# An eight-core attention and low-rank feed-forward kernel: the low-rank weights prepared in pieces of one bank, in a new order of the last iterations

## The chip, the cores and the metric

The kernel runs on all 8 cores of one Trainium2 chip. Each pair of cores has one of the four sequences. The metric is the time on the device of the slowest core, in microseconds (us), as the median of several runs.

## The reference, cut to what matters

```python
x = x + LN(attn_stack(LN(x)))       # 6 layers, D=128, 16 heads of 8, LENGTH cut in blocks
x = x + LN(ffn_stack(LN(x)))        # 3 blocks, quantised weights with a low-rank part

# one layer of attn_stack, out = [tokens, 128]
q, k, v = out @ Wq + bq, out @ Wk + bk, out @ Wv + bv
Qp, Kp  = phi(q, omega), phi(k, omega)              # exp features, 16 a head
a   = causal linear attention of Qp, Kp, v, in chunks of 128, with a running state
h1  = LN(out + a @ Wo + bo) * g1 + be1
out = LN(h1 + relu(h1 @ W1 + bf1) @ W2 + bf2) * g2 + be2

# one block of ffn_stack, weights w = (q/7.5 - 1) * scale, lora: la [32,128], lb [128,32]
y = gelu(LN(h @ w0.T + bias0 + (h @ la0.T) @ lb0.T) * g + b)
h = h + y @ w1.T + bias1 + (y @ la1.T) @ lb1.T
```

## The kernel before

A core computes one half of a sequence's output (four halves of sequences are "late" ones). Its 1024 tokens are four blocks of 256 tokens (two chunks of 128), and six layers of four blocks give 24 tasks `t`. In the last layer the first two blocks, `P0` and `P1`, are needed only for keys, values and the state; the last two, `O0` and `O1`, are computed in full. The four blocks of the layer ahead are `L0` to `L3`. Sequences of calls are written out by hand for each engine (PE, ACT, DVE, POOL, SP) and the engines meet at semaphores only. `layers(it)` is one steady iteration, in which several tasks overlap; `end()` is a list of its own for each engine, from the attention of `L2` on.

All eight PSUM banks (512 floats a partition) are in use. The table `END` gives each step of each task its bank and the order in which banks are filled. `claim` waits until the step that held the bank before has been read, `fill` counts a bank as filled, `emptied` waits until it has been read. Steps by name: `KP`, `QP` project keys and queries (`project`, `project_low`), `LQK` is `logits`, `KT` `keys_by_token`, `VP` `values`, `KV` `key_values`, `SC0`, `SC1` `scores`, `AVM` the attention sums (`attend_chunks`, `attend_state`), `T`, `AT`, `WO` the attention's output, `HT`, `XD` transposes of the normed tokens, `W1a`, `W1b`, `W2` the feed-forward products.

The feed-forward stack comes last, on 256 tokens twice (`p` = 0, 1). Its six effective 128x128 weights (`w_eff`) are prepared during the last iterations: DVE turns integers into floats (`dequantise`) and multiplies by the scales (`scale_weights`); PE transposes `lora_b` by rank (`lora_b_by_rank`, six transposes into banks 0 and 1), and adds for each weight the product of the two low-rank factors to the transposed base (`lora_weights(n)`, four and two weights, banks 0 and 1, 2 matmuls a weight); `second_weight_rows` makes two of them untransposed; `folded_weights` multiplies pairs of weights, so that a block's first product can be taken straight from the gelu of the block before; ACT copies every piece from its bank to SBUF.

After that PE writes eight bias rows into the banks of the feed-forward stack (`add_row`, a matmul of the identity with a broadcast row, 256 columns). `banks_free(p)` stands ahead of the rows: it waits for four banks of the attention stack and for the folded weights. The tail then alternates `h_feat` (transposes of the normed tokens), `lora_first`, `normed_feat`, `lora_folded`, `lora_second`, `add_h`, `add_second` for p = 0 and 1, with statistics and normalising on DVE, `rstd` (a power) on POOL and gelu on ACT.

After each layer's second norm POOL builds `x_tok` (`x_tokens(t)`, two tensor operations): the tokens to which the next layer's attention output is added (`attention_sum`). For `L0` and `L1` nobody adds to them, since `P0` and `P1` have no attention output.

Of the kernel before, what the change touches and what calls it, by code (L numbers as in the profile page):

```python
# [25 lines left out]
QBLK = 3  # L26
# [21 lines left out]
END = [("AVM", L2, (4, 5)), ("HT", L1, (6,)), ("KT", L3, (7,)), ("T", L2, (4,)), ("SC0", L3, (0, 1, 2, 3)),   # L48
       ("XD", L0, (6,)), ("AT", L2, (4,)), ("W1a", L1, (5,)), ("W1b", L1, (7,)), ("WO", L2, (4,)), 
       ("KP", P0, (6,)), ("SC1", L3, (0, 1, 2, 3)), ("W2", L1, (7,)), ("AVM", L3, (4, 5)), ("KV", L3, (6,)),   # L50
       ("LQK", P0, (2, 3)), ("T", L3, (6,)), ("HT", L2, (4,)), ("VP", P0, (7,)), ("AT", L3, (5,)), 
       ("XD", L1, (6,)), ("W1b", L2, (4,)), ("WO", L3, (5,)), ("KT", P0, (7,)), ("W1a", L2, (5,)), 
       ("KP", P1, (6,)), ("W2", L2, (7,)), ("HT", L3, (4,)), ("KV", P0, (6,)), ("W1b", L3, (5,)), 
       ("W1a", L3, (4,)), ("LQK", P1, (2, 3)), ("W2", L3, (5,)), ("XD", L2, (7,)), ("KT", P1, (6,)), 
       ("QP", O0, (4,)), ("KP", O0, (7,)), ("VP", P1, (6,)), ("XD", L3, (7,)), ("LQK", O0, (0, 1, 2, 3)), 
       ("VP", O0, (7,)), ("QP", O1, (5,)), ("KP", O1, (6,)), ("KV", P1, (7,)), ("SC0", O0, (0, 1, 2, 3)), 
       ("KT", O0, (7,)), ("LQK", O1, (4, 5, 6, 7)), ("SC1", O0, (0, 1, 2, 3)), ("AVM", O0, (4, 5)), 
       ("KV", O0, (6,)), ("SC0", O1, (0, 1, 2, 3)), ("VP", O1, (6,)), ("T", O0, (5,)), ("SC1", O1, (0, 1, 2, 3)), 
       ("AT", O0, (5,)), ("KT", O1, (7,)), ("WO", O0, (6,)), ("AVM", O1, (4, 5)), ("KV", O1, (7,)), 
       ("T", O1, (4,)), ("HT", O0, (7,)), ("AT", O1, (6,)), ("W1b", O0, (5,)), ("WO", O1, (4,)),   # L60
       ("W1a", O0, (6,)), ("W2", O0, (7,)), ("HT", O1, (4,)), ("W1b", O1, (5,)), ("W1a", O1, (6,)), 
       ("W2", O1, (5,))]
# [5 lines left out]
WEIGHT_ROWS_BANK, FOLDED_BANK = 0, 1  # L68
# [17 lines left out]
def nth(t):  # L86

    return sum(full_task(u) for u in range(t + 1))

# [18 lines left out]
def banks_of(step, t):  # L108

    if step == "LQK" and t in PREFIX:  # L110
        return BANKS[step][KEYS_BANK:]
    return END_BANKS.get((step, t), BANKS[step])
# [51 lines left out]
def sandwich(nc, gate, x, w_attn, w_ffn, layer_rows, tables, omega, q_int, q_scales_b, lora_a, q_bias, out):  # L164
# [8 lines left out]
    with ctx:  # L173
# [80 lines left out]
        LBT = sb("lora_b_by_rank", [32, NW, D])  # L254
# [47 lines left out]
        def rank_bank(w):  # L302

            return P[0:32, w // 4, D * (w % 4):D * (w % 4) + D]

        def weight_bank(w):

            return P[:, w // 4, D * (w % 4):D * (w % 4) + D]
# [32 lines left out]
        dq_step = sem("dequantised"); lb_full = sem("lora_b_full"); lb_ready = sem("lora_b_ready")  # L341
        we_full = [sem("w_eff_full_first"), sem("w_eff_full_last")]; we_ready = [sem("w_eff_ready_first"), sem("w_eff_ready_last")]
        wr_full = sem("w_eff_rows_full"); wr_ready = sem("w_eff_rows_ready")
        wm_full = sem("w_eff_folded_full"); wm_ready = sem("w_eff_folded_ready")
# [79 lines left out]
        with nc.Block() as block:  # L424
# [35 lines left out]
            def _(pe):  # L460
# [287 lines left out]
                def lora_b_by_rank():  # L748
                    pe.wait_ge(q_in, 48)
                    pe.wait_ge(scores_masked, 4 * nth(O1) - 1)  # L750
                    for w in range(NW):
                        ins = nc.tensor.transpose(rank_bank(w), LB[:, w, :], IDN[:, :])
                    ins.then_inc(lb_full, 1)

                def lora_weights(n):

                    if n == 0:
                        pe.wait_ge(wr_ready, 1)
# [7 lines left out]
                def second_weight_rows():  # L766

                    pe.wait_ge(dq_step, 2)
                    pe.wait_ge(lb_ready, 1)
                    for k in range(QBLK - 1):  # L770
                        w, bank = 2 * k + 1, P[:, WEIGHT_ROWS_BANK, D * k:D * k + D]
                        nc.tensor.matmul(bank, IDN[:, :], QW[:, w, :], start=True, stop=False)
                        ins = nc.tensor.matmul(bank, LBT[:, w, :], LA[:, w, :], start=False, stop=True)
                    ins.then_inc(wr_full, 1)

                def folded_weights():

                    pe.wait_ge(wr_ready, 1)
                    for n in range(2):
                        pe.wait_ge(we_ready[n], 1)  # L780
                    for k in range(QBLK - 1):
                        ins = nc.tensor.matmul(P[:, FOLDED_BANK, D * k:D * k + D], WR[:, k, :], WE[:, 2 * k + 2, :],
                                               start=True, stop=True)
                    ins.then_inc(wm_full, 1)
# [17 lines left out]
                def add_row(what, row, p):  # L802

                    first = what[1] == 0 or what == SUM
                    nc.tensor.matmul(by_chunk(q_half(what, p)), IDN[:, :], row.unsqueeze(1).to_broadcast([128, CPT, D]),  # L805
                                     start=first, stop=False, skip_group_check=True)

                def lora_first(k, p):
# [3 lines left out]
                    for s in range(CPT):  # L812
                        chunk = slice(CH * s, CH * s + CH)
                        ins = nc.tensor.matmul(q_half(L_1[k], p)[:, chunk], HF[:, k % 2, p, chunk], WE[:, 2 * k, :],
# [4 lines left out]
                def lora_folded(k, p):  # L819

                    pe.wait_ge(gelu_done[p], k + 1)
                    for s in range(CPT):
# [12 lines left out]
                def lora_second(k, p):  # L835

                    nc.tensor.matmul(q_half(H_T, p), WE[:, 2 * k + 1, :], GF[:, k % 2, p, :], start=False, stop=True,
# [20 lines left out]
                def end():  # L858
# [3 lines left out]
                    h1_by_feature(L1)  # L862
                    keys_by_token(L3)
                    attention_by_token(L2)
                    scores(L3, 0)
                    x_by_feature(L0)
                    attention_by_feature(L2)
                    first_product(L1, "W1a", (0, 1))
                    first_product(L1, "W1b", (2, 3))
                    out_projection(L2)  # L870
                    first_product_low(L1, "W1b", (2, 3))
                    first_product_low(L1, "W1a", (0, 1))
# [1108 lines left out]
```

## Time and profile before

| what | us |
|---|---|
| median of 3 runs (lowest to highest) | 347.11 (346.73 to 347.42) |
| the profiled execution's own time | 348.92 |
| its span, first to last instruction, slowest core | 347.2 |
| spans of the 8 cores | 344.0 to 347.2 |
| PE busy | 322.9 (93%) |
| DVE, ACT, POOL busy | 249.4, 217.1, 157.8 |

PE is TensorE's matmuls, PEld its weight loads, DVE VectorE, ACT ScalarE, POOL GpSimd, SP the engine that issues most DMAs. A group of instructions has a line of the kernel, an engine, an operation, and the tiles it writes and reads; `banks` is PSUM. A 128x128 product in f32 shows as two matmul records. PEclk is the granted TensorE clock as a share of 2.4 GHz: 0.50 is 1.2 GHz. "idle before <-releaser" says how long the engine stood before an instruction and what let it go.

### The profile page before, as it was taken

What the parts mean: (1) busy time and instruction counts of PE and PEld (TensorE: products, weight loads), DVE (VectorE), ACT (ScalarE), POOL (GpSimd) and SP (SyncE); (2) the same over time, 40 slices, a digit from 0 to 9 for tenths busy, and PEclk for the clock granted to TensorE, in tenths of its full rate; (3) what the DMA queues carried; (4) which work ended last, traced back from release to release, by engine and by line L of the source; (5) the groups of instructions that cost most, each with busy time, mean ns of one, the idle gap of its engine ahead of it and who ended that gap; (6) DMA issues with size and microseconds to landing.
All of it is one profiled execution on the core that took longest, in us unless ns stands there. A gap on an engine that the chain in (4) does not pass through costs nothing.

```text
span 347.2 us, 15251 instructions; the slowest of 8 cores (344.0 to 347.2 us)
## 1 busy us (share of the span) xinstructions
PE 322.9 (93%) x6411; PEld 270.6 (78%) x6411; DVE 249.4 (72%) x565; ACT 217.1 (63%) x463; POOL 157.8 (45%) x237
## 2 busy tenths in 40 slices
PE   7788999999999999999999999999999978898993
PEld 7666888888887888887888887888787855686683
DVE  6658678778777777885887886787796476748265
ACT  3545876776885777785687677668657673462141
POOL 4602546543754462573454475247457620253132
PEclk9999999999999999999999999999999998998799
DMA  7102200120101022001022001106000000000000
GB/s 166 52 17 79 65 5 2 34 62 24 44 4 34 2 64 65 3 2 34 4 63 64 3 3 34 34 33 171 13 4 2 3 2 2 4 2 0 1 3 30
DMA packets 4535, 10.67 MB, mean 31 GB/s; under 512 B 652, under 2 KB 2004, under 8 KB 4468
## 3 DMA queue, kind: packets, MB, share of 16 engines
q1 hardware_dynamic: 3936, 9.33, 9.3%
q8 instruction: 52, 0.85, 1.0%
q10 hardware_dynamic: 532, 0.37, 0.5%
q14 instruction: 15, 0.12, 0.1%
HBM read 9.44 MB, written 0.26 MB: 28 GB/s over the span
## 4 chain that ended last, share of the span: by engine, by line
PE 84%; issue 5%; DVE 4%; POOL 3%; ACT 3%; POOLq 0%; DVEq 0%; ACTq 0%
PE banks L512 11%; PE banks L661 11%; PE banks L483 10%; PE banks L583 7%; PE banks L598 7%; PE banks L641 6%; PE banks L591 6%; PE banks L532 4%; PE banks L648 3%; PE banks L607 3%; PE banks L616 3%; PE banks L560 2%; PE banks L548 2%; PE banks L805 2%; PE banks L565 1%
## 5 line engine op out<-in xcount | busy, mean ns | idle before, releaser
L1368 DVE TENSOR_TENSOR scores_masked<-banks,causal 128x1024 f32<-128x1024 f32 x88 | 103.6, 1220 | 25.1 <-PE banks L483 23.2
L1764 POOL TENSOR_TENSOR ln_rstd<-ln_var_eps,minus_half 128x2 f32<-128x2 f32 x22 | 15.4, 700 | 80.5 <-DVE ln_var_eps L1388 80.4
L512 PE MATMUL banks<-scores_masked,v_padded 128*32 128x128 f32 x1408 | 45.5, 274 | 3.5 <-issue 3.5
L483 PE MATMUL banks<-phi_q_by_parity,phi_k 32*64 32x128 f32 (+1 forms) x1408 | 42.2, 338 | 2.7 <-ACT phi_q L1054 1.1
L661 PE MATMUL banks<-w_ffn,ff_feat 128*128 128x128 f32 x352 | 43.9, 276 | 0.0
L512 PEld LDWEIGHTS banks<-scores_masked,v_padded 128*32 128x32 f32 x1408 | 38.3, 110 | 5.3 <-issue 5.1
L661 PEld LDWEIGHTS banks<-w_ffn,ff_feat 128*128 128x128 f32 x352 | 41.4, 191 | 0.8 <-ACT ff_feat L1119 0.4
L1119 ACT ACTIVATE ff_feat<-banks,tables_by_feature 128x256 f32<-128x256 f32 x88 | 36.8, 478 | 7.3 <-PE banks L648 5.8
L1037 ACT ACTIVATE lines_squares<-banks,b_qk 128x256 f32<-128x256 f32 x92 | 36.2, 476 | 6.8 <-PE banks L565 6.8
L483 PEld LDWEIGHTS banks<-phi_q_by_parity,phi_k 32*64 32x64 f32 x1408 | 28.1, 133 | 13.4 <-issue 3.9
L1054 ACT ACTIVATE phi_q<-banks 128x512 f32<-128x512 f32 x22 | 13.2, 598 | 37.6 <-PE banks L583 37.6
L1768 POOL TENSOR_TENSOR ln_rstd<-ln_var_eps,minus_half 128x2 f32<-128x2 f32 x22 | 15.4, 699 | 33.6 <-DVE ln_var_eps L1396 33.6
L1047 ACT ACTIVATE phi_q_by_parity<-banks,other_head_bias 128x512 f32<-128x512 f32 x44 | 30.1, 692 | 0.3 <-PE banks L583 0.3
L641 PE MATMUL banks<-h_feat_hi,w_hi 128*128 128x256 f32 x88 | 26.1, 321 | 0.0
L1787 POOL TENSOR_TENSOR x_feat_lo<-x_feat,x_feat_hi 128x256 fp32r<-128x256 f32 x24 | 17.7, 738 | 16.0 <-ACT x_feat L1091 14.4
L1792 POOL TENSOR_TENSOR h_feat_lo<-h_feat,h_feat_hi 128x256 fp32r<-128x256 f32 x22 | 16.5, 749 | 18.7 <-ACT h_feat L1103 18.7
L1080 ACT ACTIVATE attn_num_den<-banks,den_eps 128x512 f32<-128x512 f32 x22 | 15.1, 687 | 14.3 <-PE banks L532 13.2
L1415 DVE TENSOR_SCALAR x_normed_cur<-ln_in,ln_stats,ln_rstd 128x128 f32<-128x128 f32 x40 | 13.9, 389 | 13.9 <-POOL ln_rstd L1768 13.7
L1440 DVE SCALAR_TENSOR_TENSOR state<-banks,head_parity,state 128x32 f32<-128x32 f32 x84 | 17.2, 246 | 7.9 <-PE banks L548 5.7
L641 PE MATMUL banks<-h_feat_hi,w_lo 128*128 128x256 f32 x88 | 22.6, 280 | 0.0
L583 PE MATMUL banks<-lines_squares,w_lines 32*64 32x256 f32 x368 | 17.1, 410 | 3.8 <-ACT lines_squares L1037 1.4
L1087 ACT ACTIVATE attn_feat<-banks 128x256 f32<-128x256 f32 x22 | 8.5, 386 | 18.2 <-PE banks L598 18.0
(155 smaller groups left out, 741.3 us busy)
## 6 DMA issues: line engine op xcount, KB each, us to landing
w_ffn<-packed_w_ffn SPq DMA_DIRECT2D x6, 512.0 KB, 4.0
layer_rows<-packed_layer_rows SPq DMA_DIRECT2D x5, 512.0 KB, 3.7
w_attn<-packed_w_attn SPq DMA_DIRECT2D x5, 256.0 KB, 2.7
x_in_tok<-x SPq DMA_DIRECT2D x4, 128.0 KB, 5.3
q_int<-packed_q_int SPq DMA_DIRECT2D x1, 384.0 KB, 5.2
q_bias_rows<-packed_q_bias SPq DMA_DIRECT2D x1, 384.0 KB, 8.2
layer_rows<-packed_layer_rows SPq DMA_DIRECT2D x1, 320.0 KB, 6.5
out<-x_tok SPq DMA_DIRECT2D x2, 128.0 KB, 1.7
```

The lines of the kernel that those rows point to most:

```text
L483: return nc.tensor.matmul(P[where, g, CH * at:CH * at + CH * (halves.stop - halves.start)], k, q.rearrange("p h a i -> p (h a i)"), start= ...
L512: ins = nc.tensor.matmul(attn_bank(f)[to:to + 32, CH * s:CH * s + CH], VP[:, buf, s, 8 * f + 2 * g + par, :], SM[:, f, g, 1 - s, :, par, : ...
L583: ins = nc.tensor.matmul(logit_banks(t, keys)[to:to + 64, f, :], w.rearrange("p h c -> p (h c)"), QS[rg, t % 2, keys, what, :], start=(wha ...
L591: ins = nc.tensor.matmul(chunks(step, t)[:, s, :], feats[:, CH * s:CH * s + CH], w, start=True, stop=True)
L598: ins = nc.tensor.transpose(chunks(step, t)[:, s, :], tok[:, s, :], IDN[:, :])
L641: nc.tensor.matmul(half(step, t, i), w[:, l % 2, 128 * f:128 * f + 128], HFH[:, buf, :], start=(i == 0 and n == 0), stop=False, skip_group ...
L661: ins = nc.tensor.matmul(chunks("W2", t)[:, s, :], Y[:, t % 2, f, CH * s:CH * s + CH], WD[:, l, f, :], start=(first and s == 0 and f == ti ...
L1037: ins = nc.scalar.activation(QS[:, t % 2, n, what, :], half(step, t), function, bias=BQK[:, LAYERS * n + l:LAYERS * n + l + 1], scale=S_X)
L1047: return nc.scalar.activation(QE[:, t % 2, :, par, :].rearrange("p (f q) i -> p f q i", f=2), logit_banks(t, False).rearrange("p f (q i) - ...
L1119: ins = nc.scalar.activation(Y[:, t % 2, f, :], half(step, t, i), ACT.Relu, bias=column("bf1", t // NBLK * FT + f))
L1368: nc.vector.tensor_tensor(SM[:, f, 2 * pair:2 * pair + 2].rearrange("p g s h a i -> p g s (h a i)"), by_chunk_, MASK[:, :, :, :, :].rearra ...
L1787: nc.gpsimd.tensor_tensor(XL[:, t % 2, :], XT[:, t % NBLK, :], XH[:, t % 2, :].bitcast(F32), ALU.subtract).then_inc(xl_ready, 1)
```

## The change

- `END`, and `end()` on PE, ACT, DVE and POOL, are in a new order with other banks. Nothing of the steady iterations moves.
- The preparation of the low-rank weights is in pieces of two weights, each in one bank of its own turn, claimed, filled and drained by `END` like any step: `RANK` (bank 0), `WEFF0`, `WROWS`, `WFOLD` (bank 7), `WEFF1`, `WEFF2` (bank 6). `lora_b_by_rank` is two transposes of three weights' factors (96 partitions) in place of six, and ACT reads them in three copies of 32 partitions.
- `banks_free(p)` is gone. Each bias row has a `bank_free(p, bank)` of its own bank ahead of it, and no row waits for the folded weights. Three rows stand among the last attention and feed-forward steps, three behind `lora_weights(1)`, two after `lora_first(1, 0)`.
- `x_tokens(L0)` and `x_tokens(L1)` are dropped, and the counts of the waits on `xk_ready` and `gain_2` follow.
- DVE does `dequantise`, `scale_weights` and `second_biases` together, ahead of the feed-forward sum of `L3`; before, scaling stood behind the division of `O1`.

```diff
-                def banks_free(p):
-
-                    for bank in range(4 * p, 4 * p + 4):
-                        released(pe, bank, HELD_LAST[bank])
-                    pe.wait_ge(wm_ready, 1)
-                    pe.wait_ge(qb_in, 16)
-                    pe.wait_ge(qbs_ready, 1)
+                def bank_free(p, bank):
+
+                    released(pe, 4 * p + bank, HELD_LAST[4 * p + bank])
...
+                def lora_weights(k):
+
+                    step = f"WEFF{k}"
+                    claim(pe, step, O1)
                     pe.wait_ge(dq_step, 2)
-                    pe.wait_ge(lb_ready, 1)
-                    for w in range(4) if n == 0 else range(4, NW):
-                        nc.tensor.matmul(weight_bank(w), QW[:, w, :], IDN[:, :], start=True, stop=False)
-                        ins = nc.tensor.matmul(weight_bank(w), LA[:, w, :], LBT[:, w, :], start=False, stop=True)
-                    ins.then_inc(we_full[n], 1)
+                    emptied(pe, "RANK", O1)
+                    for i in range(2):
+                        w, to = 2 * k + i, pair_of_rows(step)[:, D * i:D * i + D]
+                        nc.tensor.matmul(to, QW[:, w, :], IDN[:, :], start=True, stop=False)
+                        ins = nc.tensor.matmul(to, LA[:, w, :], by_rank(w), start=False, stop=True)
+                    fill(step, O1, ins)
...
 # PE, end(), the last calls ahead of the tail
-                    lora_weights(1)
+                    lora_weights(0)
                     second_product(O1, "W1b", (2, 3))
                     second_product(O1, "W1a", (0, 1))
-                    lora_weights(0)
+                    second_weight_rows()
+                    lora_weights(1)
+                    bank_free(1, 1)
+                    add_row(L_1[0], QB[:, 0, :], 1)
+                    bank_free(0, 0)
+                    add_row(SUM, QBS[:, :], 0)
+                    bank_free(1, 0)
+                    add_row(SUM, QBS[:, :], 1)
+                    lora_weights(2)
+                    h_feat(0)
                     folded_weights()
-                    banks_free(0)
-                    add_row(L_1[1], QB[:, 2, :], 0)
-                    add_row(SUM, QBS[:, :], 0)
-                    banks_free(1)
-                    add_row(SUM, QBS[:, :], 1)
-                    add_row(L_1[0], QB[:, 0, :], 1)
-                    add_row(L_1[0], QB[:, 0, :], 0)
-                    h_feat(0)
-                    add_row(L_1[2], QB[:, 4, :], 0)
                     lora_first(0, 0)
```

PE's order in the program before, from the last weight of `lora_weights(0)` (`q_weights`, then `lora_a`) to the tail's first products (`x_normed`); the `w_eff,w_eff_rows` row is the folding, the `q_bias` rows are `add_row`, `x_tok` is `h_feat(0)`:

```order
L762 MATMUL banks<-identity,q_weights 128x128
L763 MATMUL banks<-lora_b_by_rank,lora_a 128x128
L782 MATMUL banks<-w_eff,w_eff_rows 128x128 x2
L805 MATMUL banks<-q_bias_rows,identity 128x256
L805 MATMUL banks<-q_bias_sum,identity 128x256 x2
L805 MATMUL banks<-q_bias_rows,identity 128x256 x2
L798 MATMUL banks<-identity,x_tok 128x128 x2
L805 MATMUL banks<-q_bias_rows,identity 128x256
L814 MATMUL banks<-w_eff,x_normed 128x128 x4
```

PE's order at the same place in the changed program, from the last piece of two weights (`lora_weights(2)`):

```order
L811 MATMUL banks<-q_bias_rows,identity 128x256
L811 MATMUL banks<-q_bias_sum,identity 128x256 x2
L770 MATMUL banks<-identity,q_weights 128x128
L771 MATMUL banks<-lora_b_by_rank,lora_a 128x128
L770 MATMUL banks<-identity,q_weights 128x128
L771 MATMUL banks<-lora_b_by_rank,lora_a 128x128
L802 MATMUL banks<-identity,x_tok 128x128 x2
L790 MATMUL banks<-w_eff,w_eff_rows 128x128 x2
L822 MATMUL banks<-w_eff,x_normed 128x128 x4
```

Three bias rows stand between the weights and `h_feat(0)` in place of five, and the folding stands behind `h_feat(0)`.

DVE's order in the program before, where the norm of `L3` (`x_normed_cur`) is followed by the values of `P1` and the integers' conversion:

```order
L1470 TENSOR_TENSOR ln_in<-banks,h_bias_tok 128x256
L1302 BN_STATS ln_stats<-ln_in 128x6
L1396 TENSOR_SCALAR ln_var_eps<-ln_stats 128x2
L1415 TENSOR_SCALAR x_normed_cur<-ln_in,ln_stats,ln_rstd 128x128 x2
L1454 TENSOR_TENSOR v_padded<-banks,layer_rows 128x16x2x8
L1604 TENSOR_TENSOR q_bias_first_two<-tables_by_feature 128x1
L1606 TENSOR_TENSOR q_bias_sum<-q_bias_rows 128x128
L1608 TENSOR_TENSOR q_bias_sum<-q_bias_sum,q_bias_rows 128x128
L1480 TENSOR_SCALAR q_weights<-q_int 128x768
```

DVE's order there in the changed program, from the state of `P0` (`head_parity`) to the norm of `L3`:

```order
L1456 SCALAR_TENSOR_TENSOR state<-banks,head_parity,state 128x2x16 x2
L1496 TENSOR_SCALAR q_weights<-q_int 128x768
L1502 TENSOR_TENSOR q_weights<-q_weights,q_scales_lora_b 128x768
L1620 TENSOR_TENSOR q_bias_first_two<-tables_by_feature 128x1
L1622 TENSOR_TENSOR q_bias_sum<-q_bias_rows 128x128
L1624 TENSOR_TENSOR q_bias_sum<-q_bias_sum,q_bias_rows 128x128
L1486 TENSOR_TENSOR ln_in<-banks,h_bias_tok 128x256
L1317 BN_STATS ln_stats<-ln_in 128x6
L1411 TENSOR_SCALAR ln_var_eps<-ln_stats 128x2
L1383 TENSOR_TENSOR scores_masked<-banks,causal 128x1024
L1431 TENSOR_SCALAR x_normed_cur<-ln_in,ln_stats,ln_rstd 128x128 x2
```

The five operations on the low-rank weights and biases stand ahead of the norm of `L3`, and one mask of `O0` does too.

## Rows read from the trace of the kernel before

**Rows 1.** The page's tenths of busy time and clock, 40 equal slices

```profile
PE   7788999999999999999999999999999978898993
PEclk9999999999999999999999999999999998998799
```

**Rows 2.** Spans and granted clocks of two cores

```profile
core 0: 345.2 us, clock 0.985
...
core 3: 347.2 us, clock 0.984
```

**Rows 3.** Core 3, stretches: engines' busy us, last the clock, DMA share, GB/s

```profile
285.00:290.00 5.00, 3.63 (x77) 2.55 (x81) 2.39 (x3) 2.24 (x4) 0.00 (x0) 0.66 0.00 0
...
315.00:320.00 5.00, 4.27 (x22) 3.02 (x20) 4.48 (x17) 0.60 (x1) 2.19 (x3) 0.92 0.00 0
320.00:325.00 5.00, 4.22 (x11) 3.38 (x11) 0.90 (x4) 0.38 (x1) 0.69 (x1) 0.50 0.01 2
```

**Rows 4.** Core 0, the same view, one stretch

```profile
285.00:290.00 5.00, 3.25 (x147) 2.95 (x138) 3.16 (x5) 2.24 (x4) 0.00 (x0) 1.00 0.01 3
```

**Rows 5.** Chain of waits: start, us, what; from the second product of `O1`

```profile
315.17 0.22 PE banks L762 x2
...
318.30 0.73 issue
319.04 1.04 PE banks L782 x4
320.10 0.39 ACT w_eff_folded L1144
...
320.84 4.61 PE banks L805 x10
325.45 0.79 PE banks L798 x4
...
326.71 0.73 PE banks L814 x4
```

**Rows 6.** Timeline, DVE: the normed tokens that `h_feat(0)` transposes

```profile
318.59 0.60 DVE L1557 TENSOR_SCALAR x_tok<-x_tok,out_norm_stats,out_norm_rstd 128x128 f32<-128x128 f32 x2
```

**Rows 7.** Timeline, PE: where it stood between 281 and 290

```profile
282.64 1.00 PE L483 MATMUL banks<-phi_q_by_parity,phi_k 32*64 32x256 f32 x32 [0.71 <-ACT phi_q_by_parity L1047]
...
285.22 1.16 PE L583 MATMUL banks<-lines_squares,w_lines 32*64 32x256 f32 x16 [0.99 <-ACT phi_k_tok L1071]
...
289.67 1.08 PE L512 MATMUL banks<-scores_masked,v_padded 128*32 128x128 f32 x32 [1.15 <-issue]
```

**Rows 8.** Chain of waits: what calls of PE last, and two checkpoints

```profile
255.45 0.83 PE banks L483 x32
...
269.63 0.89 PE banks L661 x8
...
299.70 0.93 PE banks L512 x32
300.63 0.68 PE banks L532 x32
```

**Rows 9.** Timeline, DVE and POOL: a pair of norm operations beside `x_tokens`, and one alone

```profile
267.52 0.73 POOL L1781 TENSOR_TENSOR x_tok<-x_normed_cur,layer_rows 128x256 f32<-128x256 f32 x1
267.59 1.54 DVE L1404 TENSOR_SCALAR h_normed<-ln_in,ln_stats,ln_rstd 128x128 f32<-128x128 f32 x2 [0.81 <-POOL ln_rstd L1764]
...
301.51 0.60 DVE L1404 TENSOR_SCALAR h_normed<-ln_in,ln_stats,ln_rstd 128x128 f32<-128x128 f32 x2 [0.47 <-POOL ln_rstd L1764]
```

**Rows 10.** Timeline, DVE: conversion and scaling of the quantised weights

```profile
280.00 1.09 DVE L1480 TENSOR_SCALAR q_weights<-q_int 128x768 f32<-128x768 int32 x1
...
303.57 0.97 DVE L1486 TENSOR_TENSOR q_weights<-q_weights,q_scales_lora_b 128x768 f32<-128x768 f32 x1
```

**Rows 11.** The page's group of the masks on DVE: busy us, mean ns

```profile
L1368 DVE TENSOR_TENSOR scores_masked<-banks,causal 128x1024 f32<-128x1024 f32 x88 | 103.6, 1220 | 25.1 <-PE banks L483 23.2
```

**Rows 12.** Timeline, PE: the six transposes by rank

```profile
301.16 0.83 PE L752 MATMUL banks<-identity,q_scales_lora_b 128*32 128x128 f32 x6
```

More of the change, by code:

```diff
@@ L88, in nth, with wanted, wanted_to @@
     return sum(full_task(u) for u in range(t + 1))
+def wanted(t):
+    return t < 0 or full_task(t + NBLK)
+def wanted_to(t):
+    return sum(wanted(u) for u in range(-NBLK, t + 1))
 def fed(t):
@@ L111, in banks_of @@
         return BANKS[step][KEYS_BANK:]
-    return END_BANKS.get((step, t), BANKS[step])
+    return END_BANKS[step, t] if (step, t) in END_BANKS else BANKS[step]
 def count_fills():
@@ L774, in second_weight_rows @@
-                    ins.then_inc(wr_full, 1)
+                        w, to = 2 * k + 1, pair_of_rows("WROWS")[:, D * k:D * k + D]
+                        nc.tensor.matmul(to, IDN[:, :], QW[:, w, :], start=True, stop=False)
+                        ins = nc.tensor.matmul(to, by_rank(w), LA[:, w, :], start=False, stop=True)
+                    fill("WROWS", O1, ins)
                 def folded_weights():
-                    pe.wait_ge(wr_ready, 1)
-                    for n in range(2):
-                        pe.wait_ge(we_ready[n], 1)
+                    claim(pe, "WFOLD", O1)
@@ L861, in end @@
                     attend_state(L2)
-                    h1_by_feature(L1)
+                    x_by_feature(L0)
                     keys_by_token(L3)
                     attention_by_token(L2)
+                    h1_by_feature(L1)
                     scores(L3, 0)
-                    x_by_feature(L0)
                     attention_by_feature(L2)
@@ L881, in end @@
                     attend_state(L3)
-                    logits(P0)
-                    attention_by_token(L3)
-                    h1_by_feature(L2)
-                    values(P0)
-                    attention_by_feature(L3)
-                    x_by_feature(L1)
-                    first_product(L2, "W1b", (2, 3))
-                    out_projection(L3)
-                    first_product_low(L2, "W1b", (2, 3))
-                    keys_by_token(P0)
-                    first_product(L2, "W1a", (0, 1))
@@ L913, in end @@
+                    second_product(L3, "W1a", (0, 1))
+                    scores(O0, 0)
+                    keys_by_token(O0)
+                    x_by_feature(L3)
                     values(P1)
-                    x_by_feature(L3)
-                    logits(O0)
-                    values(O0)
+                    scores(O0, 1)
+                    project(O1, "KP", D)
+                    project_low(O1, "KP", D)
                     project(O1, "QP", 0)
                     project_low(O1, "QP", 0)
-                    project(O1, "KP", D)
@@ L920, in end @@
-                    project_low(O1, "KP", D)
+                    values(O0)
+                    values(O1)
+                    logits(O1)
                     key_values(P1)
-                    scores(O0, 0)
-                    keys_by_token(O0)
-                    logits(O1)
-                    scores(O0, 1)
                     attend_chunks(O0, (0,))
                     key_values(O0)
+                    attend_chunks(O0, (1,))
                     scores(O1, 0)
-                    attend_chunks(O0, (1,))
+                    keys_by_token(O1)
@@ L930, in end @@
                     attend_state(O0)
-                    values(O1)
+                    key_values(O1)
                     attention_by_token(O0)
@@ L1268, in end @@
                     hidden_layer(O0, "W1a", (0, 1))
-                    second_weight_rows()
                     h1_hi(O1)
@@ L1273, in end @@
                     hidden_layer(O1, "W1a", (0, 1))
+                    lora_weights(0)
                     lora_weights(1)
-                    lora_weights(0)
+                    second_weight_rows()
+                    lora_weights(2)
+                    h_by_features(0)
                     folded_weights()
-                    h_by_features(0)
                     next_h(0, 0)
@@ L1668, in end @@
                     mask(O1, 0, 1)
-                    values(O1)
                     divide(O0)
@@ L1678, in end @@
                     divide(O1)
-                    scale_weights()
                     attention_sum(O1)
@@ L1819, in layers @@
                     if full_task(it - 3) and feeds(it - 3):
-                        x_tokens(it - 3)
+                        if wanted(it - 3):
+                            x_tokens(it - 3)
                         x_lo(it - 3)
```

291 lines of the change are left out of this document (152 added, 139 removed).

## The prediction

> **What bounds the kernel now.** I read the page's tenths of busy time first, then the cores, the stretches of the last 100 us, and the chain of waits there. PE is at nine tenths in nearly every slice until about 270 us, and then falls to seven and eight; the clock has its only low digit in the end part, in the fourth slice from the right [rows 1]. So PE sets the time, and there is something to win only where it stands or runs at 1.2 GHz, which is in the list `end()`: from some 247 us on. The change touches nothing before that.
>
> Three places in it matter.
>
> 1. *Ahead of the tail* [rows 5]. The second product of `O1` ends at 315.17. From there PE makes four weights (until 318.30, so 0.78 us a weight), waits 0.73 for ACT's copy, folds (1.04), waits for the copy of the fold (320.10), and then writes five bias rows in 4.61 us. `h_feat(0)` starts at 325.45 and `lora_first` at 326.71: 11.54 us after the second product. Yet the tokens that `h_feat(0)` transposes were ready at 318.59 + 0.60 = 319.19 [rows 6]. PE was 6.3 us late, with work of which only `w_eff` is needed that soon. The five rows took 0.92 us each because the clock was at 0.50, the 1.2 GHz level, from 320 on [rows 3]; at 2.4 GHz a row is half of it, 0.46.
>
> 2. *The middle, 281 to 290* [rows 7]. PE stood 0.71, 0.99 and 1.15 us for ACT's exponentials and the masks, and the clock of this core in 285 to 290 was 0.66 [rows 3]: 1.7 of these 5 us were lost where PE had work. Core 0, which ran the same program with its clock at 1.00 there [rows 4], has a span of 345.2 against 347.2 [rows 2]. So one such drop is worth up to 2 us, and it comes on some cores and not on others; the slowest core is one that has it.
>
> 3. *POOL's token sums.* A pair of norm operations on DVE takes 0.60 us alone, but 1.54 beside `x_tokens(L1)` on POOL [rows 9], and PE waited for that pair (the norm of `L3`, transposed by `h1_by_feature(L3)`).
>
> **The change, part by part.** I laid the calls of `end()` in the new order behind each other, each as long as in the trace (scores 0.83, half of the attention sums 0.93, half a second product 0.89, `attend_state` 0.68 [rows 8], a mask on DVE 1.22 [rows 11]), started each when its engine and its inputs were there, and compared four checkpoints.
>
> *Up to the second product of `L2` and the transposes of `L3`.* Before, this ends at 269.63 + 0.89 = 270.52 [rows 8]. In the new order the norm of `L2` stands ahead of the sums of `L1` on DVE, and that of `L3` no longer meets `x_tokens(L1)`, which is dropped: 0.94 us of the pair come back (1.54 - 0.60 [rows 9]). All together I get 269.4: **-1.1 us**. The other two dropped operations on POOL (`L0`) were waited for by nobody: nothing.
>
> The Trainium skill ("SBUF — State Buffer", section "Who interferes with whom") has DVE and GpSimd share a port pair that is locked for a whole instruction, also against a DVE operation with two SBUF inputs. This row agrees with it: 0.60 became 1.54.
>
> *From there to the end of `attend_state(O1)`.* Before: 270.52 to 300.63 + 0.68 = 301.31, so 30.8 us [rows 8]. In the new order the scores of `O0` and `O1` come earlier, with projections and values behind them as filling. But one new wait appears: on DVE, `dequantise` (1.09), `scale_weights` (0.97) [rows 10] and the bias sums (three small operations, together taken like one of these two, 1.1) now stand behind the state of `P0` and ahead of the sum and norm of `L3`. I have the state at 274.0 to 274.9, those until 278.1, sum and statistics until 279.2, one mask, and the norm at 281.0, while PE comes to `x_by_feature(L3)` at 279.35: it stands 1.6 us. Behind `x_by_feature(L3)` stand `values(P1)`, `scores(O0, 1)` and both projections of `O1`, so this wait is not covered. Later it waits 1.05 for the last masks of `O1`. I get 297.2, 27.8 us long, as long as the clock is full; since PE stands here about as before at 281 to 290, I expect a drop on the slowest core again and put in 1.4 us (between 0 as on core 0 and 2.0, the difference of the spans). **-3.0 + 1.4 = -1.6 us**.
>
> *To the second product of `O1`.* Before: 301.31 to 315.17, nearly without a gap. `second_weight_rows` moves behind it: -1.57 (2 x 0.78). Six transposes by rank, 0.83 [rows 12], become two: -0.55. Three bias rows come in: +1.38 (3 x 0.46). Two of the rows and the transposes lie in waits for ACT's and DVE's handling of `O1`'s attention, which before were partly empty: -0.4. ACT's three small copies of 0.4 in place of two lie ahead of the hidden layer of `O0`, where PE still has low products. **-1.1 us**.
>
> *To `lora_first`.* After the second product: rows of the second weights 1.57, `lora_weights(1)` 1.57, three bias rows 1.38, `lora_weights(2)` 1.57 = 6.09, then `h_feat(0)`, then 1.26 as before (325.45 to 326.71), in which the folding now lies for nothing: PE would wait there for ACT's copy of `h_feat(0)`. 7.35 in place of 11.54: **-4.2 us**. The tokens are ready 4.0 us after the second product as before (319.19 - 315.17), so they don't bind. No wait for the fold's copy is left on the path. The pieces share banks 6 and 7: `lora_weights(2)` must wait for the copy of `lora_weights(1)`, some 0.4 us on ACT, and the three bias rows between them (1.38) cover it; if not, up to 0.4.
>
> *The tail.* Before: 326.71 to 347.2, 20.5 us. One more bias row ahead of `h_feat(1)`, and ACT's copy of the fold ahead of the second block's input: up to +0.4 at its start; one row less later, -0.46. **0**.
>
> Sum: -1.1 - 1.6 - 1.1 - 4.2 = -8.0. I add 0.3 for handovers between engines that laying end to end leaves out: -7.7. Span 347.2 - 7.7 = 339.5. The execution profiled took 348.92 for it, 1.7 more; the median of the runs is 347.11, within 0.1 of the span. So 347.1 - 7.7 = **339.4 us**.
>
> **The rivals.**
>
> *The clock stays full in the middle.* For it: core 0 had it so before [rows 4], and the new order has more filling work between its waits. Against it: a wait of 1.6 in one piece. Then 339.4 - 1.4 = 338.0; if the norm of `L3` is earlier too, 336.4.
>
> *The gain ahead of the tail is all there is.* The waits in the middle are longer than laid out, since DVE and ACT are given more at once: if the middle gives 0 and the first part 0, -5.3 + 0.3 + 0.5 is 342.6. For it: the prediction of the middle rests on the longest chain of small steps. With a second clock drop in it, 344.
>
> *POOL in DVE's way, at a worse place.* `scale_weights` and the bias sums read two SBUF tiles each while POOL makes `x_tokens(L2)` and `h1_tokens(L3)` (four operations of 0.73). A pair beside such operations cost 0.94 more [rows 9]; once or twice that on DVE ahead of the norm of `L3` is 0.9 to 1.9 on PE's wait: 340.3 to 341.3. By the skill's page above a DVE operation with two SBUF inputs is blocked for the whole POOL operation, which would make this the case; the trace before has `scale_weights` at 0.97 [rows 10], no longer than its own length, so no run here shows it blocked.
>
> *Slower than before.* One mechanism: PE's wait for the norm of `L3`, with all of `scores(O0, 1)` and `O1` queued behind it. It decides from 1.6 + 7.7 = 9.3 us on. DVE's operations there sum to 3.2 us; each blocked by POOL for 1.5 us would add some 6. To reach 9.3 the low-rank weights' DMA would have to be late too, and it waits only for the state of `L1`, before `end()` begins. At 9.3 plus the clock's drop: 349.
>
> **How the numbers follow.** Chances: the forecast (338.7 to 340.2) 0.36; full clock in the middle (336 to 338.7) 0.22; POOL in the way (to 341.5) 0.15; only the tail's gain (to 344) 0.20; slower 0.04, the rest (about no change, several of these at once) 0.03. The range 336.0 to 343.8 takes in all but the last 15%. A measurement of this kernel tells 0.2% (0.7 us) from no change; nearly every case lies beyond it: faster 0.93, within 0.2% 0.03, slower 0.04.
>
> **What would show it.** In the changed profile: no stretch at half clock and no wait over 0.4 us between the second product of `O1` and `lora_first`, and 7 to 7.7 us between them; bias rows at 0.46 each; the folding directly behind `h_feat(0)`; the norm pair of `L3` (`h_normed`) at 0.6; a wait of 1 to 3 us at the transposes of `x_normed_cur` for `L3`, released by DVE. If PE instead waits ahead of `lora_weights(2)` for ACT, the pieces' shared bank is the fault; if the tail from `lora_first` is longer than 20.5, the order there is. The prediction is wrong if the middle loses what the tail gains.

## The result, and the profile after

| | before | after |
|---|---|---|
| median of 4 runs, us (lowest to highest) | 346.94 (346.73 to 347.42) | 342.55 (341.26 to 345.25) |
| ratio, 95% interval | | 0.987 (0.9844 to 0.9896) |
| the profiled execution's own time, and span of its slowest core | 348.92, 347.2 | 342.46, 340.7 |

4.4 us faster. The forecast was 7.7 us (339.4), with a range of 336.0 to 343.8. A second comparison gave 342.92 against 347.84, ratio 0.9858 (0.9825 to 0.9891); two of the eleven executions of the kernel before fell there in a slow state of the chip, at 387 us, and are left out.

PE is about as full as before, and the low digit of its clock is gone but for the last slice, where PE has little left; to compare with [rows 1]. The page's tenths of the changed kernel:

```profile
PE   7878999999999999999999999999999988899993
PEclk9999999999999999999999999999999999999997
```

Spans and clocks of two cores of the changed kernel, for [rows 2]:

```profile
core 2: 340.7 us, clock 0.995
core 3: 338.4 us, clock 0.996
```

Core 2 is the slowest; it is 2.3 us behind core 3 because it was already 2.2 us behind when it came to `end()` (its attention transposes of `L2` start at 251.46, those of core 3 at 249.23). That part is the same program in both kernels, and its length differs from core to core and execution to execution: 248.9 to 251.5 here, 250.3 to 251.6 before. So I compare by stages from there on: from PE's attention transposes of `L2` to the end of `attend_state(O1)` (the middle), to the end of the second product of `O1`, to the start of `lora_first`, and to the end of the span. Each is a difference of two rows of PE's timeline. On core 2 of the changed kernel they are these (transposes, `attend_state(O1)`, second product, `lora_first`):

```profile
251.46 0.63 PE L613 MATMUL banks<-identity,attn_num_den 128*128 128x128 f32 x4
...
298.70 0.67 PE L538 MATMUL banks<-phi_q,state 32*32 32x128 f32 x32
...
310.69 2.05 PE L667 MATMUL banks<-w_ffn,ff_feat 128*128 128x128 f32 x16
...
319.94 0.71 PE L822 MATMUL banks<-w_eff,x_normed 128*128 128x128 f32 x4
```

On core 3 of the kernel before, the transposes start at

```profile
251.29 0.63 PE L607 MATMUL banks<-identity,attn_num_den 128*128 128x128 f32 x4
```

The forecast and the measured difference (of core 2 after) stand in the last two columns:

| stage, us | before, core 0 | before, core 3 | after, eight cores | forecast against core 3 | measured against core 3 |
|---|---|---|---|---|---|
| middle | 48.72 | 49.94 | 47.4 to 47.9 | -2.7 | -2.0 |
| to the second product of `O1` | 13.94 | 13.94 | 13.35 | -1.1 | -0.6 |
| to `lora_first` | 11.44 | 11.54 | 7.20 | -4.2 | -4.3 |
| tail | 20.40 | 20.49 | 20.7 | 0 | +0.2 |
| sum | 94.50 | 95.91 | 88.6 to 89.2 | -8.0 (-7.7 with 0.3 for handovers) | -6.7 |

Against core 0, which had no clock drop in the middle, the sum is -5.3.

The stretches of [rows 3] in the changed kernel, core 2, with no half clock (columns as there):

```profile
285.00:290.00 5.00, 4.38 (x168) 3.61 (x171) 2.97 (x11) 3.31 (x8) 0.00 (x0) 1.00 0.02 3
315.00:320.00 5.00, 5.00 (x28) 3.98 (x27) 3.30 (x12) 1.43 (x4) 1.83 (x3) 1.00 0.01 2
320.00:325.00 5.00, 4.64 (x29) 3.79 (x29) 2.58 (x9) 2.06 (x5) 0.84 (x2) 1.00 0.00 0
```

The chain of waits after the second product, which ends at 312.74, for [rows 5]:

```profile
312.74 0.22 PE banks L780 x2
...
315.87 1.49 PE banks L811 x6
...
318.83 0.64 PE banks L802 x4
319.47 0.62 PE banks L790 x4
...
320.11 0.38 ACT w_eff_folded L1142
320.50 0.37 ACT x_normed L1216
...
320.92 0.71 PE banks L822 x4
```

Three bias rows (L811) take 1.49 us, 0.50 each, where five took 4.61. `h_feat(0)` (L802) follows the last weights at once, and the folding (L790) follows it while ACT copies what `h_feat(0)` made. There is no wait between the second product and `h_feat(0)`. The last rows show a new one: the second `lora_first` starts at 320.92 only, because ACT copies the folded weights ahead of the input it needs (`x_normed`, L1216).

PE's waits in the middle and ahead of the hidden layer of `O0`, for [rows 7]; in brackets how long PE stood, and what let it go:

```profile
281.42 0.44 PE L604 MATMUL banks<-identity,x_normed_cur 128*128 128x128 f32 x2 [1.21 <-DVE x_normed_cur L1431]
...
286.21 0.69 PE L589 MATMUL banks<-lines_squares,w_lines 32*64 32x256 f32 x16 [0.35 <-DVE scores_masked L1383]
...
297.69 1.08 PE L518 MATMUL banks<-scores_masked,v_padded 128*32 128x128 f32 x32 [0.39 <-DVE scores_masked L1383]
...
305.28 1.13 PE L667 MATMUL banks<-w_ffn,ff_feat 128*128 128x128 f32 x8 [0.35 <-ACT ff_feat L1136]
```

The wait for the norm of `L3` is there, 1.21 us. The second row is one that the forecast didn't have: the logits of `O1` now go to banks 0 to 3, behind the masks of `O0`'s second scores.

### The profile page after: what moved, and what is told of

Its sections match the earlier page's. It is cut to its first block, busy times and chain, and to the rows that moved or that the text cites. A ratio compares the mean times of both kernels' runs of the same rounds, so it can differ in the third digit from the quotient of the medians.

```text
span 340.7 us, 15257 instructions; the slowest of 8 cores (338.0 to 340.7 us)
## 1 busy us (share of the span) xinstructions
PE 319.9 (94%) x6407; PEld 268.0 (79%) x6407; DVE 244.6 (72%) x565; ACT 216.7 (64%) x465; POOL 155.0 (45%) x233
## 4 chain that ended last, share of the span: by engine, by line
PE 84%; issue 5%; DVE 4%; ACT 3%; POOL 3%; POOLq 0%; DVEq 0%; ACTq 0%
PE banks L667 12%; PE banks L518 11%; PE banks L489 11%; PE banks L604 7%; PE banks L589 7%; PE banks L647 6%; PE banks L597 6%; PE banks L538 4%; PE banks L622 3%; PE banks L654 3%; PE banks L613 3%; PE banks L566 3%; PE banks L554 2%; PE banks L571 1%; PE banks L473 1%
## 5 line engine op out<-in xcount | busy, mean ns | idle before, releaser
L489 PE MATMUL banks<-phi_q_by_parity,phi_k 32*64 32x256 f32 (+1 forms) x1408 | 42.2, 334 | 2.5 <-ACT phi_q L1071 1.1
L1431 DVE TENSOR_SCALAR x_normed_cur<-ln_in,ln_stats,ln_rstd 128x128 f32<-128x128 f32 x40 | 12.1, 344 | 13.7 <-POOL ln_rstd L1784 13.7
```

What stands on the lines that cost most here:

```text
L489: return nc.tensor.matmul(P[where, g, CH * at:CH * at + CH * (halves.stop - halves.start)], k, q.rearrange("p h a i -> p (h a i)"), start= ...
```

## The experiments

The theory after the result: the gain is the work that PE no longer does between tokens that are ready and `h_feat(0)`, about half of it by the clock, plus POOL's two token sums; the rest of the new order gives nothing in sum. The rivals: the pieces of one bank are what allows it; the new order of the middle is what pays.

Each kernel is compared by its stages as above; the times stand beside them. In all of them a group of the same name has another line number, as lines were added.

**Matmuls that nothing reads, in the two gaps around the folding** (kernel before, edited):

```diff
 lora_weights(0)
+released(pe, 3, HELD_LAST[3])
+keep_warm(3, 3)
 folded_weights()
+keep_warm(3, 3)
 banks_free(0)
```

> The kernel before, with three matmuls that nothing reads ahead of the folding and three behind it, where PE stood 0.73 and 0.7 us; the bias rows stay where they are. Theory (half of the gain ahead of the tail is the clock): the stretch of PE at 1.2 GHz after the folding goes, the bias rows take 0.46 us each in place of 0.92, and second product of O1 to lora_first takes 9 to 9.5 us in place of 11.4. Rival (the clock falls whatever fills these gaps, the gain is all from rows and folding leaving the path): 11.4 us and half-clock rows as before, or longer by the dummies.

Measured: ratio to the kernel before 0.9944 (0.9923 to 0.9964). Second product to `lora_first` was 8.65 us on six cores and 9.83 on two, against 11.3 to 11.5 on six cores before. The chain of waits on core 0, where L467 is the added work:

```profile
316.05 0.86 PE banks L467 x6
316.91 0.55 PE banks L782 x4
317.46 0.67 PE banks L467 x6
...
318.24 2.40 PE banks L805 x10
320.64 0.45 PE banks L798 x4
```

Useless work made the kernel faster: five bias rows take 2.40 us in place of 4.61, the folding 0.55 in place of 1.04 [rows 5]. The rows themselves and the folding didn't move. So 2.8 of the 4.2 us ahead of the tail (11.44 to 8.65 on core 0) are the clock alone, more than the half I expected. On the two cores with 9.83 it is 1.6.

**Bias rows around the folding, weights as before** (kernel before, edited):

```diff
 lora_weights(0)
-folded_weights()
-banks_free(0)
+...  (released for banks 2 to 7, q_bias here)
 add_row(L_1[1], QB[:, 2, :], 0)
-add_row(SUM, QBS[:, :], 0)
-banks_free(1)
 add_row(SUM, QBS[:, :], 1)
+folded_weights()
 add_row(L_1[0], QB[:, 0, :], 1)
+add_row(SUM, QBS[:, :], 0)
+pe.wait_ge(wm_ready, 1)
 add_row(L_1[0], QB[:, 0, :], 0)
```

> The kernel before, weights still prepared in two pieces in banks 0 and 1, but two bias rows stand ahead of the folding and two behind it, ahead of the wait for its copy; one row waits for the folded weights. Theory (rows as filling and a full clock are what counts, not the pieces of one bank): the stretch to lora_first is 8.3 to 9 us in place of 11.4, a gain of 2.4 to 3.1. Rival (the pieces are what counts): under 1 us.

Measured: 0.9897 (0.9864 to 0.9931). All eight cores have 6.85 us to `lora_first`, below what I expected, and shorter than the changed kernel's 7.20 (which has moved other work into this stage: from `attend_state(O1)` on the two are 20.79 and 20.55). Its chain of waits on core 0, from the last weight product:

```profile
317.12 0.41 PE banks L763 x2
317.54 1.06 PE banks L805 x4
318.60 0.44 PE banks L782 x4
319.04 1.30 PE banks L805 x6
320.34 0.45 PE banks L798 x4
```

Two rows cover the copy of the weights, three the copy of the fold; no gap, no half clock. The pieces of one bank are not needed for this: from `attend_state(O1)` on, all that the change does beyond these rows gives 0.24 of 4.8 us, and its tail is 0.2 longer.

**The bias rows alone undone** (changed kernel: five rows together behind the folding and its copy, ACT's order to match):

```diff
-bank_free(0, 1); add_row(L_1[0], QB[:, 0, :], 0)      # and two more, earlier
...
 lora_weights(1)
 lora_weights(2)
 folded_weights()
+emptied(pe, "WFOLD", O1)
+add_row(...)  x5
 h_feat(0)
```

> The changed kernel with its bias rows undone alone: five of them stand together ahead of h_feat(0), behind the folding and its copy, as before; the weights stay in pieces of one bank. Theory (the rows' place is the gain ahead of the tail): second product of O1 to lora_first grows from 7.2 to 10.5 or more, with PE at half clock for part of it, and the last attention steps are up to 0.8 shorter; sum 2.5 to 3.5 slower than the change. Rival (the pieces give it): 8.5 or less.

Measured: 1.0035 (1.0011 to 1.0059) of the kernel before, so slower than it. To `lora_first` 12.95 to 13.19 us on all cores, more than I expected (six weights are made in this stage, in the kernel before it was four); the stage before, at 13.36, is no shorter. The three rows that left it had lain in PE's waits: without them these are 0.94, 0.56 and 0.79 us on core 0. Core 0's chain:

```profile
315.73 0.39 ACT w_eff L1143
...
316.17 0.49 PE banks L770 x2
...
317.27 0.73 PE banks L770 x2
...
319.29 1.21 PE banks L790 x4
...
320.95 3.69 PE banks L811 x10
324.65 0.44 PE banks L802 x4
```

Without rows between them, the pieces sharing bank 6 wait for each other's copy (315.73; PE stands 0.47 us), and the clock falls there already: weight products go from 0.42 to 0.73. So the pieces cost something where nothing covers them, as the prediction had it (0.4), with a clock drop on top. PE's other two waits, 0.56 ahead of the folding and 0.47 behind it, are no fault of the pieces: the kernel before had them too, with 0.73 and 0.78. The whole gain of the change is given back, 5.3 to 6.5 us where I expected 2.5 to 3.5: with the stages' sum of 94.5 to 95.1 it stands where the kernel before did (94.50 on core 0).

**The two unread token sums alone left out** (kernel before):

```diff
-x_tokens(L0)
-x_tokens(L1)
+if wanted(t - 2): ...   # and the counts of xk_ready, gain_2
```

> The kernel before with the two token sums on POOL that nobody reads (L0, L1) left out, nothing else. Theory (DVE's norm of L3 is held up by the sum of L1 and PE waits for it): the pair of h_normed takes 0.6 in place of 1.54 us and the stretch from the attention transposes of L2 to the end of attend_state(O1) is 0.5 to 0.9 shorter. Rival (what is won there is lost again in a later wait of the middle): 0 to 0.2 shorter.

Measured: time 0.9985 (0.9959 to 1.0011), not told apart from no change. The stages tell it: of the six cores without a clock drop in the middle five took 47.96 to 48.11 there and one 48.62; the six such cores before took 48.72 to 49.03. The means differ by 0.7, as the theory had it. For [rows 9], the norm of `L3` on core 0:

```profile
266.07 0.60 DVE L1414 TENSOR_SCALAR h_normed<-ln_in,ln_stats,ln_rstd 128x128 f32<-128x128 f32 x2 [0.82 <-POOL ln_rstd L1775]
```

Alone, it is 0.60. What is won comes out of PE's wait behind it, which was 0.64 us on core 0 before and is gone. The time doesn't show it: it is that of the slowest core, and clock drops (in the middle on two cores, ahead of the tail on six) cover so small a gain.

**The two token sums put back** (changed kernel: `x_tokens(L0)` behind `h1_tokens(L1)`, `x_tokens(L1)` behind the rstd of `L3`).

> The changed kernel with the two unread token sums on POOL put back, behind h1_tokens(L1) and behind the rstd of L3. Theory (in the new order DVE and PE have room there, the norm of L3 is no longer the last to come): attention transposes of L2 to the end of attend_state(O1) stays at 47.4 to 48.1. Rival (dropping them is most of what the middle won, as in the kernel before, where leaving them out alone took 0.75 us off that stretch): 48.5 to 48.8.

Measured, one run: 345.1. The middle is 49.3 to 49.6 on seven cores, against 47.4 to 47.9 (50.9 on core 2, whose clock was 0.73 in 270 to 275). Both theories fall, mine and the rival's bound: in the new order the sums cost 1.7 us, not 0 and not 0.7. POOL and PE on core 2:

```profile
269.70 0.78 POOL L1799 TENSOR_TENSOR x_tok<-x_tok,layer_rows 128x256 f32<-128x256 f32 x1
270.44 0.70 POOL L1784 TENSOR_TENSOR ln_rstd<-ln_var_eps,minus_half 128x2 f32<-128x2 f32 x1
```

```profile
271.83 0.44 PE L604 MATMUL banks<-identity,x_normed_cur 128*128 128x128 f32 x2 [0.77 <-DVE x_normed_cur L1431]
```

In the changed kernel the same two instructions, POOL's rstd of `L2` and PE's transposes, stand at

```profile
268.58 0.72 POOL L1784 TENSOR_TENSOR ln_rstd<-ln_var_eps,minus_half 128x2 f32<-128x2 f32 x1 [0.32 <-DVE ln_var_eps L1411]
```

```profile
270.00 0.44 PE L604 MATMUL banks<-identity,x_normed_cur 128*128 128x128 f32 x2
```

The sum of `L1` stands in POOL's queue ahead of the power that the norm of `L2` waits for, and this order puts that norm on PE's path; counted from the transposes of `L2`'s attention, the row at 271.83 comes 2.1 us later than its counterpart. It also puts DVE's norm of `L3` beside `x_tok`: the pair takes 1.00. A part of the cost is where I put the sums; the change had no such place to find, since it dropped them.

**Conversion, scaling and bias sums ahead of the state of `P0`** (changed kernel, DVE's list, three calls moved up by two).

> The changed kernel with conversion, scaling and bias sums one place earlier on DVE, ahead of the state of P0, where DVE stands 4.75 us. Theory of the prediction (these operations hold up the norm of L3, and PE waits for it): the wait of 1.2 us ahead of the transposes of L3's norm goes, the middle is 0.8 to 1.2 shorter. Rival (the feed-forward product of L3 ends just as DVE gets there, so they are covered already): 0 to 0.2 shorter.

Measured, one run: 343.36, middle 47.65 to 47.98: nothing. The rival is right. On core 6 PE's wait is still 1.21:

```profile
282.44 0.44 PE L604 MATMUL banks<-identity,x_normed_cur 128*128 128x128 f32 x2 [1.21 <-DVE x_normed_cur L1431]
```

```profile
279.51 0.42 DVE L1486 TENSOR_TENSOR ln_in<-banks,h_bias_tok 128x256 f32<-128x256 f32 x1 [2.89 <-PE banks L667]
```

DVE now stands 2.89 us, for PE's second product of `L3`. The prediction blamed the wrong operations: the wait is the norm's own chain behind that product (sum, statistics, rstd, norm), for which PE has too little other work. A mask of `O0` lies in this chain too. In the changed kernel, core 2, POOL's rstd was done at 279.67 + 0.70 = 280.37, and DVE took the norm only behind the mask:

```profile
279.63 1.23 DVE L1383 TENSOR_TENSOR scores_masked<-banks,causal 128x1024 f32<-128x1024 f32 x1
280.77 0.59 DVE L1431 TENSOR_SCALAR x_normed_cur<-ln_in,ln_stats,ln_rstd 128x128 f32<-128x128 f32 x2
```

So about 0.4 of the 1.21 us is the mask's place. The norm ahead of it was not tried.

**The values of `P1` into that wait** (changed kernel; `values(P1)` ahead of `x_by_feature(L3)` on PE).

> The changed kernel with the values of P1 (0.45 us of PE) moved into PE's wait ahead of the transposes of L3's norm. Theory (the middle is a chain through PE there): 0.4 shorter middle, since scores(O0, 1) and the logits of O1 behind its masks come 0.45 earlier. Rival (the middle is set by ACT's and DVE's work for O1 later on): 0 to 0.1.

Measured, one run: 342.16, middle 47.4 to 47.95 on seven cores, 48.4 on one: nothing. The wait shrinks to 0.76, and 0.20 turns up right behind it, on core 4 (the 0.35 stood there before):

```profile
281.50 0.44 PE L604 MATMUL banks<-identity,x_normed_cur 128*128 128x128 f32 x2 [0.76 <-DVE x_normed_cur L1431]
282.73 0.88 PE L489 MATMUL banks<-phi_q_by_parity,phi_k 32*64 32x256 f32 x24 [0.20 <-DVE scores_masked L1383]
...
286.30 0.69 PE L589 MATMUL banks<-lines_squares,w_lines 32*64 32x256 f32 x16 [0.35 <-DVE scores_masked L1383]
```

What PE waits for there is DVE's masks of `O0`, whose banks the second scores and the logits of `O1` take next. Which of ACT's or DVE's work would have to move to shorten the middle was not tried.

**One swap on ACT** (changed kernel; `next_h(0, 0)` ahead of `folded_weights()`).

> The changed kernel with one swap on ACT: the second block's input is read ahead of the copy of the folded weights. Theory (lora_first(1, 0) waits for ACT, and h_feat(1) behind it is late): tail from lora_first 20.7 becomes 20.3 to 20.5, as in the kernel before. Rival (the extra bias row ahead of h_feat(1) makes it late): 20.7 stays.

Measured, one run: 341.97; tail 20.50 to 20.64, mean 20.55, against 20.65 to 20.76 after. On core 4 both parts of `lora_first` (L822) run in one:

```profile
319.70 1.16 PE L822 MATMUL banks<-w_eff,x_normed 128*128 128x128 f32 x8
```

The swap gives 0.14 us, over half of the 0.25 that the tail had lost on the mean of the cores. Whether the extra bias row is the rest was not tried.

**Only two edits on the kernel before**: the rows around the folding and the two sums left out, both as above.

> The kernel before with two small edits only: bias rows around the folding, and the two unread token sums left out. Theory (the gain is these two, the new order of the rest and the pieces of one bank give nothing in sum): middle 48.0, 13.9 to the second product, 6.9 to lora_first, tail 20.5, so 89.3 from the transposes of L2 to the end, the same as the changed kernel's 89.2, and the same time within 0.3%. Rival (the new order carries part of it): 90 or more, and slower than the change by 0.3% or more.

Measured beside the changed kernel on one chip: 343.22 (0.9872, 0.984 to 0.9903) against the change's 342.92 (0.9858, 0.9825 to 0.9891). 

> The changed kernel again, untouched, beside the other two on one chip. Expected: attention transposes of L2 to the end 88.7 to 89.3 us on each core, and 0.984 to 0.990 of the time before.

From the transposes of `L2` to the end 88.9 to 89.6 us on six cores (90.5 on two, with 49.2 in the middle), against 88.6 to 89.3 on seven cores of the change (the eighth is in the last section). The second product and `lora_first` of the two edits, core 0, 6.85 us apart:

```profile
309.60 2.05 PE L671 MATMUL banks<-w_ffn,ff_feat 128*128 128x128 f32 x16
...
318.50 1.16 PE L824 MATMUL banks<-w_eff,x_normed 128*128 128x128 f32 x8
```

The two edits do what the whole change does, to within what the times can tell. By the stages the rest of the change is worth some 0.3 us (89.3 against 89.0 on the mean of these cores).

**A better version** (changed kernel with the three edits to it above that moved an operation: DVE's, PE's and ACT's; and in the tail, with ACT's copies in the same order):

```diff
-lora_weights(2)
 h_feat(0)
-folded_weights()
+lora_weights(2)
 lora_first(0, 0); lora_first(1, 0)
 add_row(L_1[2], QB[:, 4, :], 1)
-bank_free(1, 3); add_row(L_1[1], QB[:, 2, :], 1)
+folded_weights()
 h_feat(1); normed_feat(0, 0); lora_first(0, 1)
+bank_free(1, 3); add_row(L_1[1], QB[:, 2, :], 1)
```

> The changed kernel with the two edits above, and in the tail: ACT reads the second block's input ahead of the folded weights; h_feat(0) stands ahead of lora_weights(2), the folding behind lora_first(1, 0), and one bias row of p = 1 behind lora_first(0, 1). Theory (PE comes 2 us late to tokens that are ready 4 us after the second product, and work that is needed later can fill ACT's copy): second product of O1 to lora_first 6.0 to 6.4 in place of 7.2, tail 20.3 to 20.9, with the middle 0.4 to 1.2 shorter: 1.0 to 2.4 us faster than the change. Rival (the tail is bound by PE's work, so what is moved behind lora_first lengthens it by as much): the sum of both stretches stays at 27.9.

Measured: 342.26, ratio 0.9831 (0.9807 to 0.9855). To `lora_first` 6.47 us on six cores, tail 20.50 to 20.57, middle as it was: 88.0 to 88.35 in sum, 0.9 less than the change, so the tail is not bound by PE's work alone. I had expected 6.0 to 6.4 and 1.0 to 2.4 us in sum; the middle gave nothing. Two cores had a clock drop and 8.13. The change was not timed on this chip, and its two intervals overlap with this one; that it is faster is shown by the stages only.

## Why the prediction was right or wrong

*The stage ahead of the tail, -4.2: right.* 11.54 became 7.20, 4.3 less. The terms held too: the first four weights took 3.13 us (3.14 forecast), the three rows 1.49 (1.38), the last two weights 1.47 (1.57), and from `h_feat(0)` to `lora_first` it was 1.11 (1.26). That more than half of the gain is the clock, the sum had inside without saying so.

*To the second product, -1.1: half of it.* Measured -0.6. The work taken out and put in came as summed: -1.57, -0.45 for the transposes (0.83 became 0.38), +1.38, so -0.64. The term that failed is the -0.4 for waits to be filled: up to the hidden layer of `O0` PE stood 0.87 us before and 0.79 after. The rows did fill waits (undone, they left this stage at 13.36), but the rows of the second weights, moved away, had covered the wait for that layer, which is now 0.35 (the row at 305.28).

*The middle, -2.7: size right for core 3 by two errors that cancelled in part, too much for a core without a clock drop (-1.05 on the mean of the six such cores before).* Laid end to end it came to 45.9 us at full clock; it is 47.4 to 47.9. The last masks of `O1` let PE go at 297.69, where the sum had 295.6 (297.2 less 0.93 and 0.68). I had not seen that the logits of `O1` take the banks of `O0`'s masked scores, and what follows on ACT and DVE comes later by it; that this makes up the whole 2 us is not shown, as the wait seen there is 0.35. The clock drop for which I put back 1.4 us didn't come on any core. Nor was one worth up to 2.0 there: core 3's middle before was 1.22 longer than core 0's, and another 0.59 of the difference of the spans lay ahead of these stages. The wait for the norm of `L3` came as said (to 281.42; laid out 281.0; 1.21 us long for 1.6), but not for the reason given.

*The token sums, -0.94 of DVE: right in kind.* Alone they give 0.7. That those of `L0` are waited for by nobody was true of the old order, but putting both back costs 1.7 in the new.

The Trainium skill ("SBUF — State Buffer", "Who interferes with whom") has a DVE operation with two SBUF inputs contend with a GpSimd operation that reads SBUF. The changed kernel shows it for the scaling of the weights, which met `h1_tokens(L3)`: 1.37 us where it took 0.97 [rows 10], so the trace agrees. The POOL operation beside it took 0.92, where its like took 0.73:

```profile
276.23 0.92 POOL L1819 TENSOR_TENSOR h_bias_tok<-h_bias_tok,layer_rows 128x256 f32<-128x256 f32 x1
276.60 1.37 DVE L1502 TENSOR_TENSOR q_weights<-q_weights,q_scales_lora_b 128x768 f32<-128x768 f32 x1
```

The rival built on it had the place right and the price too high, and with DVE idle behind (experiment above) it cost nothing.

*The tail, 0: +0.2*, by ACT's order.

*The rival with the measured time.* 342.6 was the price of "the gain ahead of the tail is all there is", and 342.55 was measured. That is luck: this rival has nothing from the middle, which gave 2.0 us against core 3 and 0.8 against core 0. What put the forecast 3.2 us too low is the misses above and the next one.

*From the span to the runs: the largest miss.* The sum was made against core 3 of one profiled execution, 95.91 us in these stages, which had two clock drops, and then taken off the median of the runs. In the executions of both kernels the time is 1.7 to 1.8 us more than the slowest core's span, so a median of 347.0 means a slowest core of 345.2, 2.0 less than the 347.2 I started from. That the median and the span agreed was chance: I compared a time with a span. Against the cores without that drop the sum would have been about -6.3, and measured on them are -5.3. In the second comparison the median core went from 344.1 to 339.3 and the slowest from 346.1 to 341.2, so -4.8 and -4.9. The interval of the first (3.6 to 5.4 us) takes in all of these; on the slowest core, a slow start and any clock drop come on top, in both kernels.

## What to carry to other kernels

Where TensorE stands behind a small chain (product, copy, product, copy), look at what the clock does behind it before looking at the chain: independent matmuls placed in the gaps paid 4.6 us here (11.44 to 6.85 on core 0), and even useless ones 2.8. Keep work that has its inputs early (bias rows, prefilled accumulators) as loose pieces with a wait of their own, not behind one common wait. When a sum is made against a profile, add up on a core that shows no disturbance and compare time with time and span with span; with eight cores the slowest one carries the accidents.

## What was not expected of the hardware

The clock fell on single cores with no gap to blame. In the second profile of the changed kernel, core 1, PE was busy for all of these three stretches, its last wait was 0.36 us at 303.1, and it ran at 1.2 GHz for some 10 us, by the clock of the stretches. The seven other cores kept 2.4 GHz through the same program. Its stretches:

```profile
310.00:315.00 5.00, 5.00 (x26) 3.82 (x25) 4.28 (x16) 0.66 (x2) 2.18 (x3) 0.92 0.00 0
315.00:320.00 5.00, 5.00 (x17) 3.91 (x16) 1.21 (x4) 0.53 (x2) 0.70 (x2) 0.50 0.00 2
320.00:325.00 5.00, 5.00 (x22) 4.26 (x20) 1.83 (x6) 1.03 (x4) 0.71 (x1) 0.56 0.00 0
```

That core's stages took 93.07 us where the others took 88.6 to 89.3. The same came on one core with DVE's operations moved (8.84 us to `lora_first`) and on two of the better version (8.13), with PE busy for all of 310 to 320. The other way round, the gaps around the folding stayed without a drop on two cores when only the token sums were left out (8.64 us to `lora_first`, 10.1 to 11.5 on the other six). So a gap makes a drop likely, not certain, and what decides it on a core stays open.
